# An earlier release of the second batch's first token tiles, and products of zeros on TensorE at the start, in a routed transformer block

### What does this kernel compute?

```python
q_emb = relu(cond @ W3 + b3)                    # 8 x 1024, from 8 x 512
v_sum = sum(x, axis=1, keepdims=True)           # over the 512 tokens of a batch
y = relu(((512 * x + v_sum) * q_emb[:, None, :]) @ W2 + b2)     # 8 x 512 x 1024

scores = y @ w_router                           # the 64 best tokens of each batch are routed
sel = y[routed tokens]                          # 512 rows
processed = sel + attention and gated feed-forward of sel       # float32 throughout
out = x + (y with its routed rows replaced by a gated mix of sel and processed)
```

### What does the change do?

A tile of the second batch waited until `y_biased` was at least its number less one. Tile 4 now waits for 1 (it uses the banks of tile 0) and tile 5 for 2 (the banks of tile 1); all other tiles wait as before. In addition VectorE begins with a clearing of the scratch tile `junk`, and TensorE multiplies these zeros into bank 5 (128x128 by 128x512): 7 products before the first conditioning product, 4 behind it, and 4 behind the second one, ahead of the first weight chunk. Bank 5 is started anew by the first product of tile 2. The semaphore `pool_passed`, which nothing used, is renamed `warm`.

```diff
--- before.py
+++ after.py
@@ -183,7 +183,7 @@
         d_base = sem("d_base")
         d_baseld = [sem(f"d_baseld{s}") for s in range(ST)]
         d_fin = sem("d_fin")
-        dve_passed, pool_passed = sem("dve_passed"), sem("pool_passed")
+        dve_passed, warm = sem("dve_passed"), sem("warm")
 
         qe_mm, qe_b, qe_done = sem("qe_mm"), sem("qe_b"), sem("qe_done")
         const_r = sem("const_r")
@@ -373,13 +373,23 @@
                     last = three(bank(banks + half), xk, (w8[:, kc, 0, cut], w8[:, kc, 1, cut]), kc == 0, kc == KC - 1)
                 return last
 
+            def idle_products(n):
+
+                for _ in range(n):
+                    nc.tensor.matmul(bank(5), junk[:, 0:P], junk[:, 0:512], start=True, stop=True, skip_group_check=True)
+
             def first_batch():
 
+                pe.wait_ge(warm, 1)
+                idle_products(7)
                 pe.wait_ge(d_cond, 16)
                 q_emb(0)
+                idle_products(4)
                 for kc in range(KC):
                     if kc < KC - 1:
                         q_emb(kc + 1)
+                    if kc == 0:
+                        idle_products(4)
                     pe.wait_ge(x_lo, kc + 1)
                     pe.wait_ge(w_lo, kc + 1)
                     for j in range(TT - 1):
@@ -393,7 +403,8 @@
             def y_tile(t, p, j, chunks, final=False):
 
 
-                pe.wait_ge(y_biased, t - 1)
+                first = {TT: 1, TT + 1: 2}.get(t) if isinstance(t, int) else None
+                pe.wait_ge(y_biased, t - 1 if first is None else first)
                 for kc in range(KC):
                     if j == 0:
                         pe.wait_ge(x_lo, chunks + kc + 1)
@@ -1276,6 +1287,7 @@
                 nc.vector.tensor_tensor(hT[:, :, 1, k * P:(k + 1) * P], hfull, as_f32(hT[:, :, 0, k * P:(k + 1) * P]),
                                         ALU.subtract).then_inc(h_lo, 1)
 
+            nc.vector.memset(junk[:, 0:512], 0.0).then_inc(warm, 1)
             dve.wait_ge(d_cols, 16)
             for kc in range(KC):
                 modulation(kc)
```

### Where does the old version spend its time?

The page is one execution under the profiler, slowest core; times in us unless marked ns, Lnnn a source line. Parts: engine busy times, 40 slices in busy tenths (PEclk is TensorE's granted clock), DMA queues, the critical chain, the costliest instruction groups (busy, mean ns, idle before and its releaser), DMA issues.

```text
span 1292.6 us, 17053 instructions
## 1 busy us (share of the span) xinstructions
PE 1259.3 (97%) x5880; PEld 1045.5 (81%) x5880; DVE 640.5 (50%) x929; ACT 425.9 (33%) x744; POOL 531.0 (41%) x232
## 2 busy tenths in 40 slices
PE   7989999999999999999989999999999999999997
PEld 6778888888887888888778888888888888888886
DVE  3675876867767477777755483000000001244442
ACT  4443233333242154454443342222222223222220
POOL 3432233234367134434335435444444444444442
PEclk9989999999999999999999999999999999999999
DMA  8575465456635111111123425222222222243231
GB/s 293 186 251 191 156 217 191 165 201 232 240 127 170 39 50 61 54 65 59 39 68 128 148 97 176 91 97 93 95 97 97 97 97 98 98 157 103 97 97 65
DMA packets 50583, 164.37 MB, mean 127 GB/s; under 512 B 5872, under 2 KB 6000, under 8 KB 50544
## 3 DMA queue, kind: packets, MB, share of 16 engines
q1 hardware_dynamic: 42336, 133.97, 30.8%
q10 hardware_dynamic: 5712, 20.97, 4.1%
q0 software_dynamic: 2496, 8.91, 2.0%
HBM read 126.08 MB, written 37.75 MB: 127 GB/s over the span
## 4 chain that ended last, share of the span: by engine, by line
PE 86%; DVE 8%; issue 2%; ACT 2%; DMA 0%; POOL 0%; SPq 0%; DVEq 0%; POOLq 0%; ACTq 0%
PE psum L355 28%; PE psum L357 28%; PE psum L356 28%; PE psum L518 1%; DVE plain L1338 1%; DVE plain L1507 1%; DVE split L1366 1%; DVE plain L1510 1%; DVE plain L1350 1%; ACT split L868 1%; DVE plain L1179 0%; DVE plain L1220 0%; DVE plain L1199 0%; DVE small L1218 0%; DVE split L1184 0%
## 5 line engine op out<-in xcount | busy, mean ns | idle before, releaser
L355 PE MATMUL psum<-split 128*128 128x512 f32 (+3 forms) x1832 | 709.7, 387 | 15.2 <-DVE plain L1199 4.8
L357 PE MATMUL psum<-split 128*128 128x512 f32 (+3 forms) x1832 | 698.9, 382 | 0.0
L356 PE MATMUL psum<-split 128*128 128x512 f32 (+3 forms) x1832 | 698.9, 381 | 0.0
L1043 POOL TENSOR_TENSOR split<-plain,split 128x1024 fp32r<-128x1024 f32 x152 | 370.5, 2441 | 386.2 <-ACT split L878 325.9
L355 PEld LDWEIGHTS psum<-split 128*128 128x128 f32 x1832 | 346.1, 189 | 91.1 <-issue 9.3
L357 PEld LDWEIGHTS psum<-split 128*128 128x128 f32 x1832 | 345.9, 189 | 66.2
L356 PEld LDWEIGHTS psum<-split 128*128 128x128 f32 x1832 | 346.5, 189 | 61.7
L878 ACT ACTIVATE split<-plain 128x1024 fp32r<-128x1024 f32 x112 | 118.4, 1058 | 265.4 <-PE psum L357 248.6
L1050 POOL TENSOR_TENSOR plain<-plain 128x1024 f32<-128x1024 f32 x32 | 109.0, 3407 | 215.7 <-ACT plain L764 208.1
L1518 DVE TENSOR_TENSOR plain<-plain,psum 128x512 f32 (+1 forms) x32 | 21.9, 687 | 301.3 <-PE psum L357 301.3
L1532 DVE TENSOR_TENSOR split<-plain,split 128x512 fp32r<-128x512 f32 x32 | 70.4, 2206 | 90.4 <-ACT split L1015 90.4
(11 more groups left out here) (103 smaller groups left out, 640.9 us busy)
## 6 DMA issues: line engine op xcount, KB each, us to landing
plain<-wstream SPq DMA_DIRECT2D x152, 512.0 KB, 3.3
plain<-x_t SPq DMA_DIRECT2D x64, 256.0 KB, 2.8
plain<-x_rows SPq DMA_DIRECT2D x32, 512.0 KB, 5.3
out<-plain SPq DMA_DIRECT2D x32, 512.0 KB, 4.1
y_middle<-plain ACTq DMA_DIRECT2D x16, 512.0 KB, 2.9
y_first<-plain ACTq DMA_DIRECT2D x8, 512.0 KB, 4.8
y_last<-plain ACTq DMA_DIRECT2D x8, 512.0 KB, 3.6
plain<-w SPq DMA_DIRECT2D x8, 256.0 KB, 5.7
```

What stands on the lines that cost most here:

```text
L355: nc.tensor.matmul(out_ap, w_hl[0], x_hl[0], start=start, stop=False, skip_group_check=True)
L356: nc.tensor.matmul(out_ap, w_hl[0], x_hl[1], start=False, stop=False, skip_group_check=True)
L357: return nc.tensor.matmul(out_ap, w_hl[1], x_hl[0], start=False, stop=stop, skip_group_check=True)
L1043: nc.gpsimd.tensor_tensor(dst_slot[:, 1, :], src, as_f32(dst_slot[:, 0, :]), ALU.subtract).then_inc(w_lo, 1)
```

### How fast was the old version?

| what | value |
|---|---|
| median of 3 runs | 1293.83 us (1293.06 to 1294.49) |
| profiled execution, span | 1292.6 us |
| TensorE busy in the span | 1259.3 us, 97% |
| VectorE, ScalarE, GpSimd busy | 640.5, 425.9, 531.0 us |
| chain that ended last: PE, DVE, issue, ACT | 86%, 8%, 2%, 2% |

### What was predicted before the run?

The prediction took TensorE to bound the kernel nearly everywhere. Gains of 2.1 us at the first weight chunk and 4.8 us at tile 4 sum to 6.9 us, giving 1287.0 us, range 1285.4 to 1289.9.

### Did it help?

About level: a run takes 0.24% less time than it did.

| kernel | median, us | range, us | runs |
|---|---|---|---|
| before | 1293.49 | 1292.31 to 1295.53 | 6 |
| after | 1290.78 | 1288.89 to 1292.22 | 6 |

The ratio is 0.9976 (95% interval 0.9965 to 0.9986), 2.7 us by the medians. The forecast was 6.9 us and 1287.0 us with a range up to 1289.9: the direction was right, the size was not. In a later comparison the changed kernel took 1290.91 us against 1293.29 us, ratio 0.9981 (0.9972 to 0.9990).

The account below looks back on a forecast made before the run.

Parts of the forecast that it names:

- 2.1 us forecast for the first chunk: First weight chunk, first batch: 18 products at 0.23 us take 4.1 instead of 6.2 us, gaining 2.1 us.
- 4.8 us forecast for tile 4: Tile 4, second batch: starts at 63.2 us, 2.6 us of wait stay, products end at 76.9 instead of 81.7 us.
- That TensorE is the bound and a lead won early reaches the end: Nearly the whole kernel: TensorE bounds it, so time saved on it early should reach the end.
- That the release only trades a wait for a shorter one: Tile 4: six input chunks run until 71.5 us, then 2.6 us of wait for VectorE stay, instead of 4.80 us.
- That the shorter halt leaves the clock up: Tile 4: clock fell only over the old wait's last microsecond, so the 2.6 us wait should leave it up.
- That the zeros bring the first chunk to full pace: Kernel start: zeros keep TensorE working longer than 4.01 us, so the first chunk starts at full pace, gaining 2.1 us.
- The counter-case that the prediction named: First chunk and tile 4: zeros gain 0, clock falls again costing 2.7 us; 1291.7 us; chance within 0.2% 0.07.

### Why was the prediction wrong?

**The main cause.** The kernel became 2.7 us faster (1293.49 to 1290.78 us, ratio 0.9976), not 6.9 us, because TensorE's clock was at half where the prediction had it up: it still fell in the shorter halt of tile 4 (granted clock 0.50, the lower of the two levels that the rows show), and it was not yet up at the first weight chunk. In the profile after the change seven of the 18 products of the first chunk and 13 behind the halt still run at 0.43 instead of 0.23 us, 20 x 0.2 = 4.0 us; the shortfall in the medians is 6.9 - 2.7 = 4.2 us. By its terms that profile gives 0.45 of the 2.1 us forecast for the first chunk and 1.86 of the 4.8 us forecast for tile 4. Another 0.94 us of its lead is luck, as its first chunk started earlier only because the transfer ahead of it landed earlier (in eight profiles it follows that landing by 4.08 to 4.10 us).

**That TensorE is the bound and a lead won early reaches the end: right.** The lead of 3.21 us at the first transposition of scores is 3.15 us at the end of the products. Behind that point nothing was given back to VectorE or to transfers. Ahead of it a lead is less safe: in a second profile of the changed kernel, whose first chunk was 1.5 us shorter than before the change, TensorE waited 0.36 us for VectorE ahead of the eighth chunk of the first batch (47.14 us).

**That the release only trades a wait for a shorter one: right.** Tile 4 was forecast to run six of its eight input chunks at once and then to wait 2.6 us for VectorE, whose order puts chunks 6 and 7 behind the third bias. It waited 2.94 us instead of 4.80 us, which is 1.86 us of gain; the wait was forecast 0.3 us too short. Anyone who reads only the semaphore in the diff would expect all 4.80 us; the order of the work on VectorE says otherwise.

**That the shorter halt leaves the clock up: wrong, and the largest miss (2.7 of the 4.8 us forecast for tile 4).** The prediction read from the old halt that the clock fell only in its last microsecond, and took a halt of 2.6 us to be safe. In the new one the granted clock fell shortly after 72.0 us, 2.1 to 2.5 us into the halt, and 13 products took 5.71 us, the same penalty as before the change. One fall in one trace says when the clock fell that time, not how long a halt it will stand. With the releases alone the kernel gained 1.6 us by the medians (ratio 0.9984, 0.9974 to 0.9993), with seven products at half pace behind a halt of 2.93 us. With 12 products of zeros put into the halt the clock stayed at 1.00, no product behind it was slow, and the time was 1289.04 us, 4.0 us under before: the fall was caused by the halt itself. Counted from the landing of the first weight chunk, that profile reaches the first transposition of scores 4.7 us earlier than the profile before, with a first chunk only 0.1 us shorter; so with the clock held tile 4 gives 4.6 of the 4.8 us forecast. The Trainium skill, page "TensorE: Matmul & The Clock Gate", section "HAM oscillation — how this bites in real kernels", describes a wait for DMA between groups of products, of 3 to 5 us in its example, that halves the clock for the next group. The trace agrees that a wait does this, but here a shorter one, of 2.94 us and for VectorE, was enough for 13 slow products.

**That the zeros bring the first chunk to full pace: wrong (forecast 2.1 us).** The prediction took a start that is busy without a gap, for longer than the 4.01 us after which the pace had risen before the change, to be enough. In the profile of the changed kernel the groups of 7, 4 and 4 zeros, with the conditioning products between them, kept TensorE busy from 1.20 us on and left the pace at 0.43 us until 13.86 us. With the zeros alone the kernel took 1292.84 us against 1293.07 us (ratio 0.9995, 0.9986 to 1.0005). Two things were in the way. The groups as placed do not reliably raise the clock (at the start it is read from the pace): 14 zeros in a row raised it in both profiles that had them, the 7 and 4 in one of four before the second group of conditioning products. And a clock that has risen can fall again in the waits ahead of the first chunk: it fell in a wait of 2.60 us for a transfer with the zeros alone, and with 14 zeros and the filled halt within a wait of 1.53 us that followed one of 0.83 us. That the data are zeros is not the reason: they raised the clock in the group of 14, and held it in the filled halt.

The Trainium skill, same page, section "What's actually happening", states that a kernel starts with a changing number of slow products from run to run (6, 11 or 14 in its example). The traces agree: two profiles of the changed kernel show 7 and 2 in the first chunk. Behind the halt of tile 4 the number changes too, 13 and 7 in the same two profiles. So the size of either term was never one number, and a forecast that gave both their full worth stood beyond every profile: in all four with the shorter halt left empty 7 to 13 products behind it were slow. The counter-case that the prediction named, zeros without effect and a clock that falls again in the halt, gave 1291.7 us, a gain of 2.1 us; with 2.7 us measured, that is mostly what happened.

**Left open.** What exactly the groups of zeros must be to raise the clock was not settled; only that 14 in a row did, in two profiles, and that the groups of the change did not in three of four. Nor does any profile show both losses mended in the same execution: with 14 zeros at the start and the filled halt together the kernel took 1289.36 us, about as with the filled halt alone, and in the one execution profiled the first chunk was slow once more. So it is not shown that both mended would give the whole 6.9 us.

### What carries over to other kernels?

When a wait ahead of dense products is shortened, ask first what the next wait behind it is, and then whether the clock survives that one; a penalty of 13 products at half pace (2.7 us here) was worth more than the 1.9 us of idle time saved. Filler products are worth placing in the last wait ahead of the dense work, where the clock would fall, rather than only at the start: 12 products in the halt held the clock, while those at the start did not raise it in three of four profiles and in the fourth were undone by a later wait. And a time read from a single fall or rise of the clock is an observation, not a limit to plan with.

### What did the runs show of the hardware that was not expected?

The granted clock in the windows of these traces is 1.00 until its first fall, whatever the pace: before the change the stretch from 12 to 14 us shows 1.00,

```profile
12.00:14.00 2.00, 2.00 (x6) 1.52 (x6) 1.96 (x2) 0.00 (x0) 1.82 (x1) 1.00 1.04 412
```

while its products start 0.43 us apart. At the start of a kernel the pace has to be read from the products themselves.

The transfer of the first weight chunk let ScalarE begin at 6.62 to 8.36 us in eight profiles, and the first chunk's products follow 4.08 to 4.10 us behind it. This scatter of 1.7 us is nearly as large as the gains looked at here, so single spans of different kernels should be compared from that point on.

The clock does not always fall inside the halt: in the second profile of the changed kernel, with a halt of 3.08 us, the first two products behind it still ran at full pace, the third in part, and the next seven at half pace.

```profile
73.64 0.50 PE L355 MATMUL psum<-split 128*128 128x512 f32 x1 [3.08 <-DVE split L1195]
73.98 0.39 PE L356 MATMUL psum<-split 128*128 128x512 f32 x1
74.21 0.59 PE L357 MATMUL psum<-split 128*128 128x512 f32 x1
74.59 0.63 PE L355 MATMUL psum<-split 128*128 128x512 f32 x1
```
